# Turning the inner layer of a feed-forward block by transposing transfers in place of TensorE

**Profile.** How to read it: one execution, slowest core, us unless ns; L and a number is a source line. 1 busy time by engine, 2 the same in 40 slices (tenths; PEclk the granted TensorE clock), 3 DMA queues, 4 the chain that set the end, 5 groups by cost and what they waited for, 6 DMA issues and landing times.

```text
span 877.3 us, 13968 instructions
## 1 busy us (share of the span) xinstructions
PE 813.0 (93%) x4642; PEld 447.9 (51%) x4642; DVE 582.3 (66%) x1206; ACT 480.4 (55%) x651; POOL 200.9 (23%) x320
## 2 busy tenths in 40 slices
PE   3798989999999999999979669999999999999997
PEld 2566555555556555565533224444444444444443
DVE  5477878778778787776655355666666666666663
ACT  2344535566565565565634246666666666666664
POOL 5423344443444444431212200000000000000000
PEclk9989999999999999999989879999999999999999
DMA  9354532534534435236265111111111211111110
GB/s 324 140 216 170 202 103 78 157 110 137 153 112 138 128 118 156 97 113 222 92 206 191 60 52 52 61 60 60 60 60 60 60 60 60 53 54 54 52 57 36
DMA packets 48372, 95.87 MB, mean 109 GB/s; under 512 B 5455, under 2 KB 14671, under 8 KB 48327
## 3 DMA queue, kind: packets, MB, share of 16 engines
q1 hardware_dynamic: 46560, 92.20, 32.8%
q10 hardware_dynamic: 1767, 3.10, 1.0%
HBM read 68.00 MB, written 27.28 MB: 109 GB/s over the span
## 4 chain that ended last, share of the span: by engine, by line
PE 76%; DVE 12%; DMA 6%; issue 2%; ACT 2%; POOL 1%; SPq 1%; ACTq 0%; DVEq 0%; POOLq 0%
PE bank L755 12%; PE bank L731 12%; PE bank L733 12%; PE bank L661 11%; PE bank L595 10%; DVE part L1035 7%; PE bank L636 3%; DMA w_abs<-in_w_all 3%; PE bank L744 3%; PE bank L609 3%; PE bank L643 3%; PE bank L626 3%; DMA x_in<-in_x 2%; DVE w_sums L1100 1%; DMA x_d<-x 1%
## 5 line engine op out<-in xcount | busy, mean ns | idle before, releaser
L731 PE MATMUL bank<-w_tern,xq_b 128*128 128x512 bf16 x512 | 197.6, 386 | 12.8 <-DVE hid L1171 9.9
L733 PE MATMUL bank<-w_tern,xq_b 128*128 128x512 bf16 x512 | 197.7, 386 | 0.0
L1171 DVE TENSOR_TENSOR hid<-bank,gate 128x512 f32<-128x512 f32 x128 | 88.4, 691 | 107.2 <-ACT gate L925 104.3
L925 ACT ACTIVATE gate<-bank,s_gu 128x512 f32<-128x512 f32 x128 | 87.3, 683 | 57.1 <-PE bank L733 57.1
L755 PE MATMUL bank<-w_tern,hid_t 128*128 128x512 bf16 x512 | 117.1, 382 | 1.4 <-ACT hid_t L939 1.4
L661 PE MATMUL bank<-wo_sb,att_t 128*128 128x512 f32 x256 | 116.9, 599 | 0.9 <-DVE att_t L1067 0.9
L932 ACT ACTIVATE hid<-hid,consts,hq 128x1024 f32<-128x1024 f32 x64 | 75.9, 1233 | 71.0 <-DVE hq L1188 71.0
L1174 DVE TENSOR_REDUCE hmax<-hid 128x1 f32<-128x512 f32 x128 | 87.8, 686 | 4.4
L1035 DVE TRANSPOSE_TENSOR_REDUCE part<-bank 128x16 f32<-128x512 f32 x128 | 80.2, 684 | 12.2 <-PE bank L613 12.2
L731 PEld LDWEIGHTS bank<-w_tern,xq_b 128*128 128x128 bf16 x512 | 50.7, 99 | 68.5 <-issue 14.9
L755 PEld LDWEIGHTS bank<-w_tern,hid_t 128*128 128x128 bf16 x512 | 50.2, 98 | 62.6 <-issue 6.9
(11 more groups left out here) (106 smaller groups left out, 1263.8 us busy)
## 6 DMA issues: line engine op xcount, KB each, us to landing
w_abs<-in_w_all SPq DMA_DIRECT2D x24, 512.0 KB, 5.7
w_raw<-in_w_all SPq DMA_DIRECT2D x24, 512.0 KB, 4.8
x_d<-x SPq DMA_DIRECT2D x32, 256.5 KB, 2.9
x_b<-x_d SPq DMA_DIRECT2D x32, 256.5 KB, 2.8
x_in<-in_x SPq DMA_DIRECT2D x32, 256.0 KB, 3.6
x_res<-in_x SPq DMA_DIRECT2D x32, 256.0 KB, 3.5
out_y<-y_out SPq DMA_DIRECT2D x32, 256.0 KB, 2.0
w_d<-w_t SPq DMA_DIRECT2D x24, 256.0 KB, 5.1
```

Of the source, the lines that this page charges most:

```text
L731: nc.tensor.matmul(GB[u % 2][:], xq_b[:, four, c, :], w_tern[:, unit_place(u), c, :], start=(c == 0), stop=(c == KC - 1))
L733: mm_ = nc.tensor.matmul(UB[u % 2][:], xq_b[:, four, c, :], w_tern[:, unit_place(FU + u), c, :], start=(c == 0), stop=(c == KC - 1))
L925: nc.scalar.activation(gate[:, u % 2, :], GB[u % 2][:], ACT.Silu, scale=s_gu[:, four, 0:1])\
L1171: nc.vector.tensor_tensor(hid[:, two, cols], UB[u % 2][:], gate[:, u % 2, :], ALU.mult)\
```

**Old kernel.**

| what | value |
|---|---|
| time, median of 3 (lowest to highest) | 876.93 us (875.74 to 881.68) |
| profiled execution: time, span | 879.13 us, 877.3 us |
| PE, DVE, ACT busy | 813.0 us (93%), 582.3 us (66%), 480.4 us (55%) |
| from 500 to 850 us: PE busy, DVE, ACT, mean granted clock | 339.84, 217.97, 216.29 us of 350; 0.98 |
| L925 gate (128x512), mean | 683 ns |
| L932 round (128x1024), mean | 1233 ns |
| L939 eviction of a turned half (128x1024), mean | 1106 ns |
| L1171 product, L1174 maximum (128x512), mean | 691, 686 ns |

**Computes.**

```python
x = x + xattn(layernorm(x), ctx, mask)            # x: 8 x 512 x 512, 16 heads
def bitlinear(x, w):                              # rows of x scaled by their own maximum
    return einsum('bsi,oi->bso', act_quant(x), weight_quant(w))
h = layernorm(x)
gate, up = silu(bitlinear(h, w_gate)), bitlinear(h, w_up)      # 512 -> 2048
x = x + bitlinear(gate * up, w_down)                           # 2048 -> 512
```

**Change tried.** The turns on TensorE, their PSUM banks and their evictions go. ScalarE now rounds a half and casts it to bf16 in SBUF (`hid_q`), and SyncE turns each half with a transposing transfer from SBUF to SBUF (`hid_t`, now four tiles deep). The down projection of a tile runs one step later. In SyncE's program both transfers of step t stand ahead of the store (now of tile t - 2) and of the load of tile t + 2. The loop has four peeled steps at either end in place of two.

```diff
+            def turn_hid(t, half, four, two):            # on SyncE
+                if t > 3:
+                    done = held(sp, t - 3)
+                    sp.wait_ge(y_done, 1)
+                    sp.wait_ge(y_done, done)
+                done = held(sp, t * 2 + half + 1)
+                sp.wait_ge(hid_cast, 1)
+                sp.wait_ge(hid_cast, done)
+                sp.dma_start_transpose(hid_t[:, four, 8 * half:8 * half + 8, :],
+                                       hid_q[:, two, half * (F // 2):(half + 1) * (F // 2)]).then_inc(hid_t_in[four], 16)
...
-                if t.a or t.c > 0:
-                    store_y(t - 1, (t.c + 1) % 2)
-                if t.a:
+                for half in range(2):
+                    turn_hid(t, half, t.c % 4, t.c % 2)
+                if t.a or t.c > 1:
+                    store_y(t - 2, t.c % 2)
+                if t.a or 2 <= t.c < NS - 2:
                     load_tile(t + 2, (t.c + 2) % 4)
...
-            def down(t, two):                            # on TensorE
-                pe.wait_ge(hid_t_out, count(t * 2 + 2))
+            def down(t, four, two):
+                pe.wait_ge(hid_t_in[four], count(((t - four) // 4) * 32 + 32))
...
                 for u in range(FU):
-                    if more:
+                    if peeled != NS - 1:
                         gate_up(t + 1, u, nxt)
-                    if u in (1, 2):
-                        if peeled == 0:
-                            pe.wait_ge(x1_out, (0, 32, 31)[u])
-                        turn_hid(t, u - 1, t.c % 2)
...
-                down(t, t.c % 2)
+                    down(t - 1, (t.c + 3) % 4, (t.c + 1) % 2)
...
+            def round_hid(t, half, two):                 # on ScalarE
+                if half == 0:
+                    act.wait_ge(h_step, count(t * 5 + 4))
+                cols = slice(half * (F // 2), (half + 1) * (F // 2))
+                nc.scalar.activation(hid[:, two, cols], hid[:, two, cols], ACT.Identity,
+                                     scale=hq[:, two:two + 1], bias=consts[:, 5:6]).then_inc(hid_rounded, 1)
+
+            def cast_hid(t, half, four, two):
+                act.wait_ge(hid_rounded, count(t * 2 + half + 1))
+                if half == 0 and t > 1:
+                    act.wait_ge(hid_t_in[(four + 2) % 4], count(((t - 2 - (four + 2) % 4) // 4) * 32 + 32))
+                cols = slice(half * (F // 2), (half + 1) * (F // 2))
+                nc.scalar.activation(hid_q[:, two, cols], hid[:, two, cols], ACT.Identity,
+                                     bias=consts[:, 2:3]).then_inc(hid_cast, 1)
...
+                for half in range(2):
+                    round_hid(t, half, two)
+                    if more:
+                        silu(t + 1, 2 * half, nxt)
...
+                    cast_hid(t, half, t.c % 4, two)
...
+                    if more:
+                        silu(t + 1, 2 * half + 1, nxt)
```

More of the change, by code:

```diff
@@ L110, in over_tiles @@
 def over_tiles(eng, step):
-    for t in (0, 1):
+    for t in range(4):
         step(Lin(t))
-    with eng.Fori(0, (NS - 4) // 4) as i:
+    with eng.Fori(0, (NS - 8) // 4) as i:
         for k in range(4):
-            step(Lin(2 + k, 4, i))
-    for t in (NS - 2, NS - 1):
+            step(Lin(4 + k, 4, i))
+    for t in range(NS - 4, NS):
         step(Lin(t))
@@ L156, in build @@
         w_tern, _ = place("w_tern", [P, UNITS, KC, 512], BF16, region_w)
+        region_t = cursor[0]
         xn_hi.append(sb("xn_hi1", [P, KC, S], F32R))
         xn_lo.append(sb("xn_lo1", [P, KC, S], F32R))
+        hid_t, at = place("hid_t", [P, 4, F // P, P], BF16, region_t)
+        assert at <= cursor[0]
         wo_sb = sb("wo_sb", [P, KC, D])
@@ L193, in build @@
         assert at <= cursor[0]
-        hid_t = sb("hid_t", [P, 2, F // P, P], BF16)
+        hid_q = sb("hid_q", [P, 2, F], BF16)
         xq_b = sb("xq_b", [P, 4, KC, P], BF16)
@@ L233, in build @@
         hq = sb("hq", [P, 2])
-        s_y = sb("s_y", [P, 2])
+        s_y = sb("s_y", [P, 4])
         bank = [stack.enter_context(nc.psum_tensor(f"bank{i}", [P, 512], F32)) for i in range(8)]
         SC, PJ, OX, PV, DEN = bank[0:4], bank[4], bank[5], bank[6], bank[7]
-        GB, UB, HB, YB = bank[0:2], bank[2:4], bank[4:6], bank[6:8]
+        GB, UB, YB = bank[0:2], bank[2:4], bank[6:8]
         x1_d = nc.dram_tensor("x1_d", [NS, P, X1W], F32)
@@ L262, in build @@
         x1_b_in = [sem(f"x1_b_in{k}") for k in range(4)]
+        hid_t_in = [sem(f"hid_t_in{k}") for k in range(4)]
         y_stored = [sem(f"y_stored{k}") for k in range(2)]
@@ L267, in build @@
         pv_done, o_proj, xq_turned, w_sum = sem("pv_done"), sem("o_proj"), sem("xq_turned"), sem("w_sum")
-        gu_done, hid_turned, y_done = sem("gu_done"), sem("hid_turned"), sem("y_done")
+        gu_done, y_done = sem("gu_done"), sem("y_done")
         wq_hi_out, xn_hi_out, q_hi_out, k_hi_out = sem("wq_hi_out"), sem("xn_hi_out"), sem("q_hi_out"), sem("k_hi_out")
@@ L272, in build @@
         w_round, w_t_out, w_abs_act = sem("w_round"), sem("w_t_out"), sem("w_abs_act")
-        gate_out, hid_rounded, hid_t_out = sem("gate_out"), sem("hid_rounded"), sem("hid_t_out")
+        gate_out, hid_rounded, hid_cast = sem("gate_out"), sem("hid_rounded"), sem("hid_cast")
         ln1_step, xn_first = sem("ln1_step"), sem("xn_first")
@@ L427, in step @@
                         sp.wait_ge(xq_stored[k], 16 * NS // 2)
-                if t.a or t.c > 0:
-                    store_y(t - 1, (t.c + 1) % 2)
-                if t.a:
+                for half in range(2):
[3 more added lines that the diff above has]
+                if t.a or 2 <= t.c < NS - 2:
                     load_tile(t + 2, (t.c + 2) % 4)
             over_tiles(sp, step)
+            store_y(Lin(NS - 2), NS % 2)
             store_y(Lin(NS - 1), (NS - 1) % 2)
@@ L735, in gate_up @@
                 mm_.then_inc(gu_done, 1)
[L737 to L746, removed]
-            def down(t, two):
-                pe.wait_ge(hid_t_out, count(t * 2 + 2))
+            def down(t, four, two):
+                pe.wait_ge(hid_t_in[four], count(((t - four) // 4) * 32 + 32))
                 if t - 1 > 0:
@@ L754, in down @@
                         pe.wait_ge(w_tern_in[2 * FU + f // KC], 16)
-                    mm_ = nc.tensor.matmul(YB[two][:], hid_t[:, two, f, :],
+                    mm_ = nc.tensor.matmul(YB[two][:], hid_t[:, four, f, :],
                                            w_tern[:, unit_place(2 * FU + f // KC), f % KC, :],
@@ L782, in step @@
                 peeled = None if t.a else t.c
-                more = peeled != NS - 1
                 nxt = (t.c + 1) % 4
                 for u in range(FU):
-                    if more:
+                    if peeled != NS - 1:
                         gate_up(t + 1, u, nxt)
-                    if u in (1, 2):
-                        if peeled == 0:
-                            pe.wait_ge(x1_out, (0, 32, 31)[u])
-                        turn_hid(t, u - 1, t.c % 2)
                     if peeled == 0 and u in (0, 3):
@@ L795, in step @@
                 if peeled == 0:
-                    pe.wait_ge(att_out, NS)
-                if peeled == 1:
-                    pe.wait_ge(xq_out, NS)
-                down(t, t.c % 2)
-                if peeled == 0:
                     pe.wait_ge(xq_out, 31)
                     turn_xq(31)
+                else:
+                    if peeled == 1:
+                        pe.wait_ge(att_out, NS)
+                        pe.wait_ge(xq_out, NS)
+                    down(t - 1, (t.c + 3) % 4, (t.c + 1) % 2)
             over_tiles(pe, step)
+            down(Lin(NS - 1), (NS - 1) % 4, (NS - 1) % 2)
         @block.scalar
@@ L926, in silu @@
                     .then_inc(gate_out, 1)
[L928 to L940, removed]
+            def round_hid(t, half, two):
[11 more added lines that the diff above has]
+                                     bias=consts[:, 2:3]).then_inc(hid_cast, 1)
             normalised(27)
@@ L961, in step @@
                 two = t.c % 2
[L962 to L977, removed]
+                for half in range(2):
+                    round_hid(t, half, two)
+                    if more:
+                        silu(t + 1, 2 * half, nxt)
+                    if not t.a and t.c == 0 and half == 0:
+                        turned_xq(29)
+                        normalised(31)
+                    cast_hid(t, half, t.c % 4, two)
+                    if not t.a and t.c == 0 and half == 1:
+                        rounded(31)
+                    if more:
+                        silu(t + 1, 2 * half + 1, nxt)
                 if not t.a and t.c == 0:
@@ L1168, in hidden @@
                     if (t - 1) * 2 > 0:
-                        dve.wait_ge(hid_turned, count((t - 1) * 2))
+                        dve.wait_ge(hid_cast, count((t - 1) * 2))
                 cols = slice(u * 512, (u + 1) * 512)
@@ L1189, in hidden_scale @@
```

(8 more changed lines are left out.)

**Estimate beforehand.** TensorE bounded the old step at 11.22 us; after the change the load's chain would, at 13.0 us. 1.8 us more on 28 steps is 50 us, the end adds some 4, first steps return about 3: 928 us, range 890 to 985.

**Effect.** Run time went up by 2.9%.

The changed kernel takes 903.63 us (median of 4, 899.9 to 905.3) against 877.43 us before (median of 4) on the same chip: ratio 1.029, 95% interval 1.025 to 1.033. It is slower by 2.9%.

The account below looks back on a forecast made before the run.

Parts of the forecast that it names:

- TensorE bounds the stage, and the turns taken out are worth 0.88 us a step: Steady feed-forward stage: TensorE sets the 11.22 us step; removing two groups of turns saves 0.88 us, 28 us over 32 tiles.
- the 10.4 us that the prediction named: Feed-forward step: about 10.4 us of matmuls are left on TensorE once the turns are taken out.
- The load, behind the second cast and the second transfer, sets the step: SyncE's queue: the load of the tile after next waits behind both transfers and a store; the next tile's first matmul waits for it.
- 10.6 us from the step's first matmul to the load's landing, before any cost of the transfer: Feed-forward step: second cast ends at about 7.8 us, plus 0.1 wait, 0.55 store to load, 2.1 landing.
- the sum: The chain from a step's first gate-up matmul to the load's landing: 10.6 us, with the transfer 13.0 us.
- the saving is gone already: Feed-forward loop: closing over the 10.6 us chain, it loses the 0.88 us a step before any transfer cost.
- 2.4 us for the transfer, the middle between a plain issue and twice a load's landing, a step of 13.0 us and 50 us in all: Feed-forward step: between 11.0 and 14.8 us it took 13.0 us, 1.8 us more on 28 steps, 50 us.
- The upper bound: Feed-forward step: a transfer holding queue and engines for twice a load's 2.1 us gives a step of 14.8 us.
- The end adds 4 us, the first steps give back 3: Kernel's end: four ScalarE passes in series and a transfer before the last product add some 4 us; first steps return about 3.
- The other side: transfers almost for nothing, 868 us: Feed-forward step: transfers cost almost nothing beside the load, step 10.9 us, kernel 868 us; faster by over 1% had chance 0.07.

Follow-up runs that it names:

- all three faster orders: Changed kernel with store and load ahead of both transfers, between them, or between them but waiting for the second cast: 859.69, 862.08 and 865.13 us.

**Why the prediction came out as it did.**

A step here is one tile's turn in the feed-forward loop. The main cause of the 2.9% is where the change put the load of the tile after next in SyncE's program. Both transposing transfers stand ahead of it, so it leaves only after ScalarE's second cast and after the second transfer's issue, 9.49 us into the step in place of 1.88 us, and lands after TensorE is ready for it. The step grew from 11.25 to 12.18 us, 26.0 us over the 28 tiles concerned. With nothing changed but the store and the load moved in front of the transfers, the kernel took 859.69 us, 0.979 of the time before. The Trainium skill ("DMA: Bandwidth & Descriptors", section "Rules for kernel authors") says to issue a transfer early and wait for it late. These two orders agree with that, 903.63 us against 859.69 us (on two chips, where the kernel before took 877.43 and 881.35 us).

- *TensorE bounds the stage, and the turns taken out are worth 0.88 us a step.* Mostly right: with the load out of the way the step fell from 11.25 to 10.59 us, 0.67 us. The other 0.2 us is an idle gap inside each step of the loop, for which the profile names no cause; the last steps, peeled off the loop, lack it and run at 10.39 us, the 10.4 us that the prediction named.
- *The load, behind the second cast and the second transfer, sets the step.* Right, and it is the main point: TensorE waits for that load in every step, and the wait goes when the order alone is changed (step 10.59 us).
- *10.6 us from the step's first matmul to the load's landing, before any cost of the transfer.* Right in size, partly because its errors cancel. In the trace the second cast ends 7.35 us into the step (7.8 was reckoned), the waits of SyncE come to 0.3 us (0.1), store to load is 0.60 us, the landing 2.1 to 2.4 us, and 0.23 us, which the sum left out, passes until the matmul: about 10.6 us with a landing of 2.1. With the load behind the second cast but ahead of the second transfer, the step measured 10.76 us.
- *So "the saving is gone already".* Wrong, and it did not follow from the prediction's own figures: 10.6 us is still 0.65 us under the old step of 11.25 us, and next to the 10.59 us that TensorE needs. That order, with the load between the second cast and the second transfer, took 865.13 us, 0.979 of the time before. The wait for the cast alone would have left nearly the whole gain. What loses it is the second transfer standing ahead of the load, 1.42 us of the step.
- *2.4 us for the transfer, the middle between a plain issue and twice a load's landing, a step of 13.0 us and 50 us in all.* This is the step of the sum that failed, in size only. The transfer costs 1.24 us of issue on SyncE's queue and makes the load land about 0.3 us later (2.4 us against 2.1), 1.5 us together. The step was 12.18 us, and 28 steps cost 26.0 us, not 50; that is nearly all of the 24 us by which the forecast of 928 us was too high. The upper bound took the transfer at 4.2 us and set the load behind the whole of it. The second transfer takes 3.1 us from the start of its issue; the load is issued 2.07 us after that start, while the transfer still moves, and lands only 0.3 us later than a load did before.
- *The end adds 4 us, the first steps give back 3.* The end added 4.7 us, of which 1.2 us is the last product at a lower granted clock (6.14 us against 4.98), a term that the sum doesn't have. The first three steps gave back 4.9 us. The stage also began 1.5 us sooner, less than its start differs from trace to trace.
- *The other side: transfers almost for nothing, 868 us.* It didn't come. Even plain copies of the same bytes in the same place, with 0.47 us of issue, gave a step of 11.29 us and 880.15 us, the time of the kernel before.

The traffic on the DMA engines is not the cause. They are busy 0.41 of the time from 566 to 816 us in the changed kernel and 0.47 in the same window with the load in front, which is the faster one by 5% of time. ScalarE's casts (1.14 us each, where the evictions they replace took 1.11) are not the cause either, as all three faster orders keep them.

**What to carry to other kernels.**

When work moves to a queue that runs in program order, look at what already stands in that queue: a prefetch with 9 us to spare lost all of it here to a wait and the issue of one transfer in front of it, and the wait alone would have fitted. Reckon the loop from the wait to the prefetch's use and compare it with what the busiest engine needs; the issue time of a transfer is part of that chain even where its bytes are not. Order the queue by what is ready first and put transfers that wait for this step's results last.

**What the runs showed of the hardware.**

A transposing transfer of 128x1024 bf16 from SBUF to SBUF holds SyncE's queue for 1.24 us, against 0.47 us for a plain copy of the same bytes, and lands 3.1 us after the start of its issue, against 2.3 us. Over the whole changed kernel (min/median/max ns of one issue):

```profile
L435 SPq DMA_TRANSPOSE hid_t<-hid_q x64: 1232/1237/2255, 523.2 to 889.0; - x64
```

The Trainium skill ("Advanced Engine Details and Errata", section "X-Bar Transpose (TRN2)") says of such transfers that they "are as fast as regular DMAs". At 256 KB each that doesn't hold here from the start of the issue to the landing. The longer issue makes up that difference: from its end to the landing the two take alike, 1.9 and 1.8 us. While the second transfer of the step shown above is issued, the DMA engines move next to nothing (busy share 0.00 from 649.68 to 650.50 us, 0.07 from there to 650.92, and about 1 after that).

The DMA engines are busy longer with it all the same. From 600 to 668 us the queue's packets took 18.3% of the engines' time before, 31.9% with 12 plain copies and 42.2% with 11 transposing transfers; an estimate from these is 0.8 us of all 16 engines for a copy and 1.5 us for a transposing transfer (the loads and stores taken as the same in all three).

It also moves in small packets. The page of the changed kernel counts 73039 packets under 512 B, and 5455 stood there before; over 64 transfers that is 1056 more for each.

```profile
DMA packets 115958, 112.68 MB, mean 125 GB/s; under 512 B 73039, under 2 KB 82255, under 8 KB 115911
```
